# A mixture-of-experts stage whose output bias comes by DMA instead of by a matmul, with the load queue put in another order

## The chip, the cores and the metric

The kernel runs on one core of a Trainium2 chip. A core has a matmul engine (PE, TensorE), a vector engine (DVE, VectorE), an activation engine (ACT, ScalarE), a general engine (POOL, GpSimd), and a fifth instruction stream (SP, SyncE) that does nothing here but wait and issue DMAs. Each engine runs its own instructions in order, and the engines wait for each other by semaphores. The metric is device time in microseconds (us) of one launch.

## The reference

Four layers on 1024 rows of 512 numbers, each added to its input after a layernorm: a graph convolution, a mixture of experts, a Chebyshev graph convolution of eight steps, and a linear layer in fp8. The change touches the second; the third follows it.

```python
weights, selected = jax.lax.top_k(gate_logits, K)          # K = 2 of E = 8 experts
weights = jax.nn.softmax(weights.astype(jnp.float32), axis=-1)
h = jax.nn.relu(jnp.einsum('sbd,edf->sbef', x, W1) + b1)   # 512 -> 256
y = jnp.einsum('sbef,efd->sbed', h, W2) + b2               # 256 -> 512, b2 is 8 x 512
out = jnp.einsum('sbe,sbed->sbd', comb, y)
hs = jax.nn.relu(jnp.einsum('sbd,df->sbf', x, Ws1) + bs1)
shared = jnp.einsum('sbf,fd->sbd', hs, Ws2) + bs2
out = out + 1.0 / K * shared
```

## The kernel before, in words

The mixture of experts computes only the two chosen experts of a row. The 2048 pairs of a row and an expert are sorted by expert and cut into `BLKS` = 23 blocks of 128 rows, each with a single expert. DVE finds which expert a block has (`expert`, and from it `places`, the place of its weights in the buffer `W`), and PE reads that place into a register for each block (`place_of`).

A block b goes through these steps:

- POOL gathers its rows from `x_dram` into `xs` (`gather`, five buffers).
- PE transposes them (`block_turn`), ACT and DVE split the result into a high and a low part (`xb_hi`, `xb_lo`).
- PE computes the hidden layer (`block_hidden`, 13 matmuls), ACT applies relu into `hb`, PE transposes it (`block_hidden_turn`), ACT and DVE split it (`hb_hi`, `hb_lo`).
- PE computes the output (`block_out`): six matmuls of 128x512, and a seventh that adds the expert's bias. Its stationary operand is `picks`, a column that selects the row of the block's expert, and its moving operand `b12`, which holds the biases of all experts.
- DVE copies the bank into the output buffer `yb` (three buffers), and POOL scatters it to `y_dram` (`scatter`), four turns of its own loop behind the gathers until the gathers are at an end.

PE's order in turn b of the block loop is `block_hidden(b)`, `block_turn(b + 2)`, `block_out(b - 1)`, `block_hidden_turn(b)`. DVE's is `xb_lo(b + 2)`, `yb(b - 1)`, `hb_lo(b)`, and in the turns 0 to 4 the two halves of the low part of an expert's weights (`expert_lo`, for experts 3 to 7). ACT's is `hb(b)`, `xb_hi(b + 2)`, `hb_hi(b)`, and in the turns 0 to 3 the high part of an expert's weights (`expert_hi(b + 4)`). In turn 20 ACT also splits the first weights of the Chebyshev layer (`wc_hi` from `wc_raw0`), and stands in its order until they are there.

SP issues the loads in one order: the weights of experts 5 and 7 once the first two blocks are transposed; at 8 finished `block_out` the first half of the count matrix `AT` (4 DMAs of 512 KB), at 17 its second half, at 18 `wc_raw0` (1 MB); and when the last scatters have landed, `mixed`, the block outputs back in the order of the rows (16 DMAs of 256 KB). These are the lines after the loads of the experts:

```python
for part in range(2):
    sp.wait_ge(yb_done, (NB, 2 * NB + 1)[part])
    for k in range(part * NB // 2, (part + 1) * NB // 2):
        sp.dma_start(AT[:, k, :].bitcast(F32), at_dram[:, k, :]).then_inc(at_back, 16)
sp.wait_ge(yb_done, 2 * NB + 2)
sp.dma_start(wc_raw0[:, :, :], wc_in[0].rearrange("(k p) n -> p k n", p=P)).then_inc(wc_ld, 16)
for i in range(YS):
    sp.wait_ge(scattered[i], 16 * ((BLKS - i + YS - 1) // YS))
```

After the block loop PE computes four products of the shared expert, then sums over `AT` for the degrees (which need all of `AT`), then the Chebyshev layer, whose rows come from `mixed` by way of DVE.

## Time and profile before

| | |
|---|---|
| median of 3 runs | 684.96 us (684.69 to 685.69) |
| the profiled execution | 686.26 us |
| its span in the profile | 684.5 us |
| PE busy | 633.3 us, 93% of the span |
| DVE, ACT, POOL busy | 55%, 30%, 27% |
| mean granted TensorE clock | 0.973 |

The span is the stretch from the first to the last instruction of the profiled execution; 1.8 us of its time lie around it. A line number is that of the kernel before; matmuls written by a helper all have line 1453, so that the names of the operands tell them apart.

### The profile page before, as it was taken

The numbers are of one execution on the slowest core, as the hardware profiler recorded it, in microseconds if no ns is written. First come the engines' busy times: TensorE is split into PE (matmuls) and PEld (weight loads), VectorE is DVE, ScalarE is ACT, GpSimd is POOL, SyncE is SP. The second block draws the span as 40 slices with busy tenths as digits, with TensorE's granted clock in tenths as the row PEclk, the third lists the DMA queues.
The fourth block names the chain that finished last, engine by engine and source line by source line (L and its number), as shares of the span: only waits on it lengthen the run. The fifth ranks groups of instructions, "written<-read, shape, count | busy, mean of one in ns | idle before, by whom it ended". The sixth has DMA issues, their size and how long they took to land.

```text
span 684.5 us, 9034 instructions
## 1 busy us (share of the span) xinstructions
PE 633.3 (93%) x3367; PEld 522.9 (76%) x3368; DVE 373.9 (55%) x601; ACT 204.2 (30%) x324; POOL 186.4 (27%) x226
## 2 busy tenths in 40 slices
PE   3799999989999978899999999999999999996945
PEld 2688778868999856788888888888888888885831
DVE  7999477679654468623323422422423423365967
ACT  2466645537333415610111111111111111103241
POOL 5633674136554344120020020020020020025212
PEclk9999999899999998999999999999999999998987
DMA  6031252627474656202001001001010010220006
GB/s 216 33 123 71 89 186 78 230 69 271 143 258 129 256 197 235 92 1 62 0 4 59 1 9 52 0 17 44 0 28 33 0 48 14 70 87 28 16 2 123
DMA packets 28830, 57.75 MB, mean 84 GB/s; under 512 B 3348, under 2 KB 8230, under 8 KB 28664
## 3 DMA queue, kind: packets, MB, share of 16 engines
q1 hardware_dynamic: 24456, 43.86, 18.7%
q0 software_dynamic: 4336, 13.37, 6.4%
q8 instruction: 25, 0.41, 0.3%
q14 instruction: 13, 0.11, 0.1%
HBM read 39.66 MB, written 17.56 MB: 84 GB/s over the span
## 4 chain that ended last, share of the span: by engine, by line
PE 78%; DVE 8%; DMA 4%; issue 4%; ACT 3%; POOL 2%; SPq 0%; DVEq 0%; POOLq 0%; ACTq 0%
PE bank L1453 73%; PE bank L1467 2%; DMA wc_raw<-wc_in 1%; PE bank L1704 1%; DMA bias<-bias_in 1%; DVE oh_rows L969 1%; PE bank L1505 1%; DVE qtmp_x L1373 1%; DVE oh_cols L969 1%; DMA mixed<-y_dram 1%; PE bank L1733 1%; DVE xq L1378 1%; DVE stats L925 1%; ACT xh L720 1%; ACT wc_hi L708 1%
## 5 line engine op out<-in xcount | busy, mean ns | idle before, releaser
L1453 PE MATMUL bank<-c_hi,AT 128*128 128x512 f32 x448 | 176.0, 393 | 0.0
L1453 PE MATMUL bank<-c_lo,AT 128*128 128x512 f32 x448 | 175.5, 392 | 0.0
L708 ACT ACTIVATE c_hi<-b,degs 128x512 fp32r<-128x512 f32 x56 | 40.5, 724 | 259.5 <-DVE b L1290 259.2
L1290 DVE SCALAR_TENSOR_TENSOR b<-bank,degs,b 128x512 f32<-128x512 f32 x56 | 42.0, 750 | 120.9 <-PE bank L1453 116.9
L1453 PE MATMUL bank<-wc_hi,xT_hi 128*128 128x512 f32 x256 | 101.3, 396 | 2.2 <-DVE xT_lo L931 2.0
L1453 PE MATMUL bank<-wc_lo,xT_hi 128*128 128x512 f32 x256 | 100.5, 393 | 0.0
L1453 PE MATMUL bank<-wc_hi,xT_lo 128*128 128x512 f32 x256 | 100.4, 392 | 0.0
L1453 PEld LDWEIGHTS bank<-c_hi,AT 128*128 128x128 f32 x448 | 85.0, 190 | 17.6
L1453 PEld LDWEIGHTS bank<-c_lo,AT 128*128 128x128 f32 x448 | 84.8, 189 | 17.6
L611 POOL TENSOR_TENSOR wc_lo<-wc_raw,wc_hi 128x2048 fp32r<-128x2048 f32 x6 | 27.6, 4606 | 251.2 <-ACT wc_hi L708 251.2
L1285 DVE TENSOR_TENSOR b<-bank,b 128x512 f32<-128x512 f32 x56 | 38.6, 689 | 89.1 <-PE bank L1453 89.0
L1453 PEld LDWEIGHTS bank<-wc_hi,xT_hi 128*128 128x128 f32 x256 | 48.6, 190 | 13.0 <-DVE xT_lo L931 2.5
L1453 PEld LDWEIGHTS bank<-wc_hi,xT_lo 128*128 128x128 f32 x256 | 48.6, 190 | 10.3
L1453 PEld LDWEIGHTS bank<-wc_lo,xT_hi 128*128 128x128 f32 x256 | 48.7, 190 | 10.0
L1248 DVE SCALAR_TENSOR_TENSOR c_lo<-b,degs,c_hi 128x512 fp32r<-128x512 f32 x56 | 41.7, 745 | 5.5 <-ACT c_hi L708 4.7
L604 POOL TENSOR_SCALAR veps<-meanvar 128x1 f32<-128x1 f32 x32 | 18.9, 590 | 82.4 <-DVE meanvar L926 82.1
L1453 PE MATMUL bank<-oh_rows,oh_cols 128*128 128x192 bf16 (+6 forms) x346 | 28.7, 234 | 8.0 <-DVE oh_rows L969 5.2
L1453 PE MATMUL bank<-W,xb_hi 128*128 x184 | 35.8, 292 | 0.1
L1453 PEld LDWEIGHTS bank<-oh_rows,oh_cols 128*128 128x128 bf16 x346 | 24.6, 100 | 12.9 <-DVE oh_rows L969 5.8
L645 POOL DMA_INDIRECT xs<-x_dram,from_row x23 | 24.5, 1067 | 26.0 <-PE bank L1704 21.9
L1453 PE MATMUL bank<-W,hb_hi 128*128 x92 | 30.4, 411 | 1.1 <-DVE hb_lo L1231 1.0
L605 POOL TENSOR_TENSOR rstd<-veps,nhalf 128x1 f32<-128x1 f32 x32 | 28.8, 901 | 2.7
(251 smaller groups left out, 1036.5 us busy)
## 6 DMA issues: line engine op xcount, KB each, us to landing
exp_raw<-w_in SPq DMA_DIRECT2D x16, 512.0 KB, 5.9
wc_raw<-wc_in SPq DMA_DIRECT2D x8, 1024.0 KB, 5.4
at_dram<-at_stage SPq DMA_DIRECT2D x16, 256.0 KB, 2.2
AT<-at_dram SPq DMA_DIRECT2D x8, 512.0 KB, 5.8
mixed<-y_dram SPq DMA_DIRECT2D x16, 256.0 KB, 5.5
x<-x_in SPq DMA_DIRECT2D x8, 256.0 KB, 6.9
x_dram<-xrows SPq DMA_DIRECT2D x8, 256.0 KB, 2.0
x_spill<-x SPq DMA_DIRECT2D x8, 256.0 KB, 4.0
```

What stands on the lines that cost most here:

```text
L604: link(nc.gpsimd.tensor_scalar(veps[:, i, m:m + 1], meanvar[:, i, m, 1:2], EPS, None, ALU.add))
L605: link(nc.gpsimd.tensor_tensor(rstd[:, i, m:m + 1], veps[:, i, m:m + 1], nhalf[:, 0:1], ALU.pow))
L611: nc.gpsimd.tensor_tensor(out_lo, raw, hi.bitcast(F32), ALU.subtract).then_inc(done, 1)
L645: nc.gpsimd.indirect_dma_start(xs[:, b % XS, :], None, x_dram, bass.IndirectOffsetOnAxis(from_row[:, b:b + 1], 0))\
L708: nc.scalar.activation(out_ap, in_ap, ACT.Copy, scale=scale).then_inc(done, 1)
L720: nc.scalar.activation(normed(i, m), rows, ACT.Identity, bias=shift[:, i, m:m + 1], scale=rstd[:, i, m:m + 1]).then_inc(ln_norm, 1)
L969: return nc.vector.tensor_tensor(out[g % 3][:, :, :, :], tiles, j, ALU.is_equal)
L1248: nc.vector.scalar_tensor_tensor(c_lo[i][:, m, :], bs[i][:, m, :], degs[:, DINV1, m:m + 1], c_hi[i][:, m, :].bitcast(F32), ALU.mult, ALU.s ...
L1285: nc.vector.tensor_tensor(bs[i][:, m, :], bank[m % 4][:, :], bs[i][:, m, :], ALU.subtract).then_inc(xw_taken, 1)
L1290: return nc.vector.scalar_tensor_tensor(bs[i][:, m, :], bank[4 + m % banks][:, :], degs[:, factor, m:m + 1], bs[i][:, m, :], ALU.mult, ALU ...
L1453: return nc.tensor.matmul(out_ap, lhsT, rhs, start=start, stop=stop)
L1467: last = nc.tensor.transpose(bank[turn_bank(i, m)][:, k * P:(k + 1) * P], normed(i, m)[:, k * P:(k + 1) * P], ident[:, :])
```

## The change

The matmul that adds the output bias leaves `block_out`. In its place SP reads the expert of a block from a new tile `blk_expert` into a register, and loads that expert's row of `b2` from device memory into all 128 partitions of the block's output buffer (256 KB written). DVE then adds the bank to the buffer where it copied it. `yb` has four buffers instead of three. SP's queue has a new order. The rest of the diff merges semaphores (`off_ready`, `off_row`, `wcol_ready`, `deg1_kept` become higher counts of others), to the same waits.

```diff
-XS, YS = 5, 3
+XS, YS = 5, 4
@@ SP
             sp.wait_ge(rows_stored, 16 * NB)
+
+            def load_bias(b):
+
+                if b >= YS:
+                    sp.wait_ge(scattered[b % YS], 16 * (b // YS))
+                e = sp.value_load(blk_expert[0:1, b:b + 1], min_val=0, max_val=NR - 1)
+                sp.dma_start(yb[:, b % YS, :], b2_in[bass.ds(e, 1), :].rearrange("e n -> (e n)").partition_broadcast(P)).then_inc(bias_ld[b % YS], 16)
+
+            sp.wait_ge(places_ready, 1)
+            for b in range(YS):
+                load_bias(b)
             sp.wait_ge(xb_turned, PARKED)
             sp.wait_ge(exp_hi_done, 4)
             load_expert(5)
             load_expert(7)
+            for b in range(YS, NB + YS):
+                load_bias(b)
...
             for part in range(2):
-                sp.wait_ge(yb_done, (NB, 2 * NB + 1)[part])
+                sp.wait_ge(yb_done, (NB, 2 * NB + 2)[part])
+                if part == 1:
+                    sp.dma_start(wc_raw0[:, :, :], wc_in[0].rearrange("(k p) n -> p k n", p=P)).then_inc(wc_ld, 16)
+                    for b in range(2 * NB + YS - 1, BLKS):
+                        load_bias(b)
                 for k in range(part * NB // 2, (part + 1) * NB // 2):
                     sp.dma_start(AT[:, k, :].bitcast(F32), at_dram[:, k, :]).then_inc(at_back, 16)
-            sp.wait_ge(yb_done, 2 * NB + 2)
-            sp.dma_start(wc_raw0[:, :, :], wc_in[0].rearrange("(k p) n -> p k n", p=P)).then_inc(wc_ld, 16)
-            for i in range(YS):
-                sp.wait_ge(scattered[i], 16 * ((BLKS - i + YS - 1) // YS))
+                if part == 0:
+                    for b in range(NB + YS, 2 * NB + YS - 1):
+                        load_bias(b)
+            for b in range(BLKS - YS, BLKS):
+                sp.wait_ge(scattered[b % YS], 16 * (b // YS + 1))
@@ DVE
+            nc.vector.tensor_copy(blk_expert[:, :], expert[0:1, 0:BLKS])
...
             def block_out(b):
                 dve.wait_ge(yb_done, b + 1)
-                if b >= YS:
-                    dve.wait_ge(scattered[b % YS], 16 * (b // YS))
-                nc.vector.tensor_copy(yb[:, b % YS, :], bank[1 + b % 2][:, :]).then_inc(yb_kept, 1)
+                dve.wait_ge(bias_ld[b % YS], 16 * (b // YS + 1))
+                nc.vector.tensor_tensor(yb[:, b % YS, :], bank[1 + b % 2][:, :], yb[:, b % YS, :], ALU.add).then_inc(yb_kept, 1)
@@ PE, block_out
-                t.append((picks[:, b:b + 1].broadcast_to([BR, P]), b12[:, F:]))
```

On SP, ahead of the loads of experts 5 and 7 (`exp_raw_138` and `exp_raw_140`), there stood one after the other before:

```order
L453 DMA exp_raw_139<-w_in 128x2x512
L453 DMA exp_raw_138<-w_in 128x4x256 [waits exp_hi_done,xb_turned,rows_stored]
L453 DMA exp_raw_138<-w_in 128x2x512
L453 DMA exp_raw_140<-w_in 128x4x256
L453 DMA exp_raw_140<-w_in 128x2x512
```

and now, of which the first four rows come four times:

```order
L494 TENSOR_LOAD blk_expert [waits places_ready,rows_stored]
L494 ISA x2
L495 ISA
L495 DMA yb<-b_in 128x512
...
L451 DMA exp_raw_138<-w_in 128x4x256 [waits exp_hi_done,xb_turned]
L451 DMA exp_raw_138<-w_in 128x2x512
```

So a register load and a DMA of each of the first four blocks stand ahead of the experts' weights.

On SP, around the second half of `AT`, before:

```order
L507 DMA AT<-at_dram 128x1024 [waits yb_done]
L507 DMA AT<-at_dram 128x1024 x3
L509 DMA wc_raw_189<-wc_in 128x4x512 [waits yb_done]
L514 DMA mixed_165<-y_dram 128x512 [waits scattered2,scattered1,scattered0]
```

and now, where the row with `scattered3` is block 19's and the one with `scattered2` block 22's:

```order
L519 DMA wc_raw_190<-wc_in 128x4x512 [waits yb_done]
L494 TENSOR_LOAD blk_expert [waits scattered3]
...
L494 TENSOR_LOAD blk_expert [waits scattered2]
L494 ISA x2
L495 ISA
L495 DMA yb<-b_in 128x512
L523 DMA AT<-at_dram 128x1024 x4
```

The weights moved ahead of the matrix, and the matrix behind the bias of the last block, which waits for the scatter of block 18.

Of the kernel before, what the change touches and what calls it, by code (L numbers as in the profile page):

```python
# [36 lines left out]
P = 128  # L37
# [37 lines left out]
XS, YS = 5, 3  # L75
# [33 lines left out]
def build(nc, x_in, src_in, dst_in, w0_in, bias0_in, wg_in, bg_in, w1_in, b1_in, bs1_in, w2_in, b2_in,  # L109
          wc_in, bias1_in, wf_in, out):  # L110
    ctx = ExitStack()
    with ctx:
# [5 lines left out]
        def sem(name):  # L118
            return ctx.enter_context(nc.semaphore(name))
# [114 lines left out]
        picks = at("picks", [BR, BLKS + 1], F32R, 203.875)  # L234

# [71 lines left out]
        off_ready = sem("off_ready")  # L307
        off_row = sem("off_row")
# [4 lines left out]
        wcol_ready = sem("wcol_ready")  # L313
# [64 lines left out]
        scattered = [sem(f"scattered{i}") for i in range(YS)]  # L378
        shared_done = sem("shared_done")
# [7 lines left out]
        deg1_kept = sem("deg1_kept")  # L387
# [49 lines left out]
        def _(sp):  # L437
# [52 lines left out]
            sp.wait_ge(rows_stored, 16 * NB)  # L490
            sp.wait_ge(xb_turned, PARKED)
            sp.wait_ge(exp_hi_done, 4)
            load_expert(5)
            load_expert(7)  # L494
            def load_cheb(s):  # L495

                sp.wait_ge(wchi_done, s)
                sp.wait_ge(wclo_done, s)
                src = wc_in[s] if isinstance(s, int) else wc_in[bass.ds(s, 1), :, :].rearrange("e a b -> (e a) b")
                sp.dma_start(wc_raw[:, :, :], src.rearrange("(k p) n -> p k n", p=P)).then_inc(wc_ld, 16)  # L500
# [43 lines left out]
        def _(pool):  # L544
# [130 lines left out]
            for m in range(NB):  # L675
                ln_rows(2, m)
                if m == 1:
                    pool.wait_ge(deg1_kept, 1)
                    nc.gpsimd.tensor_tensor(degs[:, DINV1, :], degs[:, DEG1, :], nhalf[:, :], ALU.pow).then_inc(deg1_pow, 1)
# [26 lines left out]
        def _(act):  # L706
# [148 lines left out]
            for m in range(NB + 4):  # L855
                if m < NB:
                    normalise(2, m, x[:, m, :])
                if 1 <= m <= NB:
                    turn_hi(2, m - 1)
                if m >= 4:  # L860
                    act.wait_ge(xw_done, m - 3)
                    copy(bs[0][:, m - 4, :], bank[m % 4][:, :], b_done)
                    if m == 4:
                        act.wait_ge(dinv1_ready, 1)
                    scaled_hi(0, m - 4, 0)
                if m == 4:
                    cheb_hi(1, 1)
# [44 lines left out]
        def _(dve):  # L912
# [38 lines left out]
            nc.vector.tensor_tensor(off[:, 0:1], off[:, 2:3], off[:, 3:4], ALU.max).then_inc(off_ready, 1)  # L951
# [6 lines left out]
            dve.wait_ge(off_row, 1)  # L958
# [44 lines left out]
            def general_path():  # L1003
# [20 lines left out]
                nc.vector.tensor_scalar(wcol[:, 3:4], wcol[:, 3:4], 1.0, None, ALU.max).then_inc(wcol_ready, 1)  # L1024
# [167 lines left out]
            link(nc.vector.tensor_scalar(moved[:, :], expert[0:1, 0:BLKS], float(PARKED), 3.0, ALU.is_ge, ALU.mult))  # L1192
            nc.vector.tensor_tensor(places[:, :], expert[0:1, 0:BLKS], moved[:, :], ALU.add).then_inc(places_ready, 1)
# [59 lines left out]
            for m in range(NB + 5):  # L1253
                if m == 2:
                    dve.wait_ge(deg1_done, 1)
                    nc.vector.tensor_scalar(degs[:, DEG_POS, :], bank[4][:, 0:NB], 0.0, None, ALU.is_gt)
                    nc.vector.tensor_scalar(degs[:, DEG1, :], bank[4][:, 0:NB], 1e-30, None, ALU.max).then_inc(deg1_kept, 1)
# [12 lines left out]
                if m == 3:  # L1270
                    dve.wait_ge(deg1_pow, 1)
                    link(nc.vector.tensor_tensor(degs[:, DINV1, :], degs[:, DINV1, :], degs[:, DEG_POS, :], ALU.mult))
                    nc.vector.tensor_scalar(degs[:, M2_DINV1, :], degs[:, DINV1, :], -2.0, None, ALU.mult)
                    nc.vector.tensor_scalar(degs[:, NEG_DINV1, :], degs[:, DINV1, :], -1.0, None, ALU.mult).then_inc(dinv1_ready, 1)
                    dve.wait_ge(dinv1_ready, 1)
# [175 lines left out]
        def _(pe):  # L1451
# [34 lines left out]
            pe.wait_ge(off_ready, 1)  # L1486
            nc.tensor.transpose(bank[3][0:1, 0:P], off[:, 0:1], ident[:, :]).then_inc(off_row, 1)
# [66 lines left out]
            def general_path():  # L1554
# [3 lines left out]
                pe.wait_ge(wcol_ready, 1)  # L1558
# [177 lines left out]
            def block_out(b, where):  # L1736
# [9 lines left out]
                t.append((picks[:, b:b + 1].broadcast_to([BR, P]), b12[:, F:]))  # L1746
# [49 lines left out]
            def cheb(cast):  # L1796
# [21 lines left out]
                pe.wait_ge(deg1_kept, 1)  # L1818
# [70 lines left out]
```

## Rows read from the trace of the kernel before

**Rows 1.** The page: PE's busy us, share of the span, instructions

```profile
PE 633.3 (93%) x3367; PEld 522.9 (76%) x3368; DVE 373.9 (55%) x601; ACT 204.2 (30%) x324; POOL 186.4 (27%) x226
```

**Rows 2.** Timeline, PE in turns 13 to 15: start us, us, what

```profile
205.45 0.38 PE L1733 MATMUL bank<-ident,hb 128*128 128x128 f32 x2
...
209.03 0.39 PE L1453 MATMUL bank<-b,picks 128*128 128x512 f32 x1
209.26 0.38 PE L1733 MATMUL bank<-ident,hb 128*128 128x128 f32 x2
...
211.38 0.70 PE L1453 MATMUL bank<-W,hb_hi 128*128 x2
```

**Rows 3.** Timeline, DVE in turn 1, and the next turn's first row

```profile
160.00 0.68 DVE L1204 TENSOR_TENSOR xb_lo<-bank,xb_hi 128x512 fp32r<-128x512 f32 x1
160.59 0.67 DVE L1210 COPY yb<-bank 128x512 f32<-128x512 f32 x1
161.19 0.41 DVE L1231 TENSOR_TENSOR hb_lo<-bank,hb_hi 128x256 fp32r<-128x256 f32 x1
...
163.79 0.68 DVE L1204 TENSOR_TENSOR xb_lo<-bank,xb_hi 128x512 fp32r<-128x512 f32 x1
```

**Rows 4.** Busy time of DVE from 156.79 to 176.39 us

```profile
156.79:176.39 19.60, 19.60 (x28) 1.00 0.67 230
```

**Rows 5.** Timeline, DVE and POOL: output of block 13, its scatter

```profile
209.46 0.69 DVE L1210 COPY yb<-bank 128x512 f32<-128x512 f32 x1 [0.29 <-PE bank L1453]
210.10 0.42 DVE L1231 TENSOR_TENSOR hb_lo<-bank,hb_hi 128x256 fp32r<-128x256 f32 x1
...
213.17 0.99 POOL L651 DMA_INDIRECT y_dram<-yb,to_row  x1 [0.30 <-issue]
```

**Rows 6.** Timeline, DVE: the places of the experts

```profile
148.74 0.17 DVE L1193 TENSOR_TENSOR places<-expert,moved 1x23 int32<-1x23 f32 x1
```

**Rows 7.** Timeline, DVE behind its own register load and branch

```profile
12.83 0.69 DVE L925 BATCH_NORM_STATS2 stats<-x 128x6 f32<-128x512 f32 x1 [0.90 <-issue]
```

**Rows 8.** Timeline, SP's queue in turns 17 and 18

```profile
220.90 1.75 SPq L507 DMA_DIRECT2D AT<-at_dram  x4
224.71 0.38 SPq L509 DMA_DIRECT2D wc_raw<-wc_in  x1
```

**Rows 9.** Busy times, granted clock, DMA share and GB/s by stretch

```profile
148.00:153.00 5.00, 4.17 (x21) 2.92 (x20) 4.89 (x12) 0.62 (x2) 3.78 (x5) 1.00 0.53 152
186.60:197.00 10.40, 10.40 (x75) 9.58 (x74) 6.19 (x13) 4.09 (x9) 5.14 (x6) 1.00 0.94 340
260.00:264.50 4.50, 4.42 (x11) 3.48 (x12) 4.29 (x10) 1.63 (x3) 2.23 (x5) 0.50 1.05 393
```

**Rows 10.** Expert 5's second load, issued at 153.4 us, to landing

```profile
DMA to landing us min/median/max: 7.6/7.6/7.6
```

**Rows 11.** Timeline, ACT in turns 1 and 2 of the block loop

```profile
161.02 1.92 ACT L708 ACTIVATE W<-exp_raw 128x2048 fp32r<-128x2048 f32 x1 [0.55 <-DMA exp_raw<-w_in]
...
163.11 0.59 ACT L708 ACTIVATE xb_hi<-bank 128x512 fp32r<-128x512 f32 x1
```

**Rows 12.** DMA issues: KB of each, median us to landing

```profile
bias<-bias_in SPq DMA_DIRECT2D x2, 256.0 KB, 7.1
x_dram<-xrows SPq DMA_DIRECT2D x8, 256.0 KB, 2.0
```

**Rows 13.** The chain that ended last: ACT in turn 20, last scatter

```profile
233.78 1.92 ACT wc_hi L708
...
243.81 2.75 DMA y_dram<-yb,to_row
```

**Rows 14.** Timeline, PE in turn 21, behind ACT's split

```profile
236.01 0.33 PE L1733 MATMUL bank<-ident,hb 128*128 128x128 f32 x1 [0.32 <-ACT hb L835]
```

**Rows 15.** Timeline, PE: the sums over AT

```profile
249.07 3.86 PE L1453 MATMUL bank<-AT,onecol 128*2 128x512 f32 x16
```

**Rows 16.** A scatter issued at 221.87 us, to landing

```profile
DMA to landing us min/median/max: 8.2/8.2/8.2
```

More of the change, by code:

```diff
@@ L234, in build @@
         picks = at("picks", [BR, BLKS + 1], F32R, 203.875)
+        blk_expert = at("blk_expert", [1, BLKS], I32, 203.25)
         xb_hi = at("xb_hi", [P, 2, D], F32R, 32)
@@ L306, in build @@
         idx_kept = sem("idx_kept")
-        off_ready = sem("off_ready")
-        off_row = sem("off_row")
         path_ready = sem("path_ready")
@@ L312, in build @@
         index_rows = sem("index_rows")
-        wcol_ready = sem("wcol_ready")
         tab_ready = sem("tab_ready")
@@ L378, in build @@
         scattered = [sem(f"scattered{i}") for i in range(YS)]
+        bias_ld = [sem(f"bias_ld{i}") for i in range(YS)]
         shared_done = sem("shared_done")
@@ L386, in build @@
         deg1_done = sem("deg1_done")
-        deg1_kept = sem("deg1_kept")
         deg1_pow = sem("deg1_pow")
@@ L677, in _ @@
                 if m == 1:
-                    pool.wait_ge(deg1_kept, 1)
+                    pool.wait_ge(dinv1_ready, 1)
                     nc.gpsimd.tensor_tensor(degs[:, DINV1, :], degs[:, DEG1, :], nhalf[:, :], ALU.pow).then_inc(deg1_pow, 1)
@@ L863, in _ @@
                     if m == 4:
-                        act.wait_ge(dinv1_ready, 1)
+                        act.wait_ge(dinv1_ready, 2)
                     scaled_hi(0, m - 4, 0)
@@ L950, in _ @@
             link(nc.vector.tensor_scalar(off[:, 3:4], off[:, 1:2], -1.0, -float(BELOW), ALU.mult, ALU.add))
-            nc.vector.tensor_tensor(off[:, 0:1], off[:, 2:3], off[:, 3:4], ALU.max).then_inc(off_ready, 1)
+            nc.vector.tensor_tensor(off[:, 0:1], off[:, 2:3], off[:, 3:4], ALU.max).then_inc(idx_rows, 1)
             dve.wait_ge(idx_turned, 1)
@@ L957, in _ @@
             nc.vector.tensor_copy(sT[:, :].rearrange("p (t h) -> p t h", h=2), turned[:, 1, :, :]).then_inc(idx_kept, 1)
-            dve.wait_ge(off_row, 1)
+            dve.wait_ge(idx_turned, 2)
             link(nc.vector.tensor_reduce(offall[:, :], bank[3][0:1, 0:P], AX_X, ALU.max))
@@ L1023, in general_path @@
                 link(nc.vector.tensor_tensor(wcol[:, 3:4], wcol[:, 1:2], wcol[:, 2:3], ALU.subtract))
-                nc.vector.tensor_scalar(wcol[:, 3:4], wcol[:, 3:4], 1.0, None, ALU.max).then_inc(wcol_ready, 1)
+                nc.vector.tensor_scalar(wcol[:, 3:4], wcol[:, 3:4], 1.0, None, ALU.max).then_inc(diag_ready, 1)
                 dve.wait_ge(index_rows, 2)
@@ L1256, in _ @@
                     nc.vector.tensor_scalar(degs[:, DEG_POS, :], bank[4][:, 0:NB], 0.0, None, ALU.is_gt)
-                    nc.vector.tensor_scalar(degs[:, DEG1, :], bank[4][:, 0:NB], 1e-30, None, ALU.max).then_inc(deg1_kept, 1)
+                    nc.vector.tensor_scalar(degs[:, DEG1, :], bank[4][:, 0:NB], 1e-30, None, ALU.max).then_inc(dinv1_ready, 1)
                 if m < NB:
@@ L1274, in _ @@
                     nc.vector.tensor_scalar(degs[:, NEG_DINV1, :], degs[:, DINV1, :], -1.0, None, ALU.mult).then_inc(dinv1_ready, 1)
-                    dve.wait_ge(dinv1_ready, 1)
+                    dve.wait_ge(dinv1_ready, 2)
                 if m >= 5:
@@ L1485, in _ @@
             last.then_inc(idx_turned, 1)
-            pe.wait_ge(off_ready, 1)
-            nc.tensor.transpose(bank[3][0:1, 0:P], off[:, 0:1], ident[:, :]).then_inc(off_row, 1)
+            pe.wait_ge(idx_rows, 3)
+            nc.tensor.transpose(bank[3][0:1, 0:P], off[:, 0:1], ident[:, :]).then_inc(idx_turned, 1)
             def y_block(m):
@@ L1557, in general_path @@
                 mm(bank[3][0:NW, 0:2 * PAIRS], ones_w[:, :], diag[:, :, :], True, True).then_inc(index_rows, 1)
-                pe.wait_ge(wcol_ready, 1)
+                pe.wait_ge(diag_ready, 3)
                 mm(bank[3][0:1, 0:NW + 1], wcol[:, 3:4], tri[:, :], True, True)
@@ L1817, in cheb @@
                         turn(2, m + 2)
-                pe.wait_ge(deg1_kept, 1)
+                pe.wait_ge(dinv1_ready, 1)
                 def step(s, i, final=False):
```

## The prediction

> **What bounds the kernel now.** I read the page first: PE is busy for 93% of the span [rows 1], so a matmul taken off it is worth its length wherever PE is what the stage waits for. So the timeline of PE in the block loop comes next. From one `block_hidden_turn` to the next it is 3.81 us (209.26 - 205.45), with no idle time, and the matmul that adds the bias takes 0.23 us of them (209.26 - 209.03) [rows 2]. The reader should then ask whether PE is alone in being full. In the turns that carry the experts' low parts, DVE is full as well: from 160.00 to 163.79 it makes one turn in 3.79 us [rows 3], and from 156.79 to 176.39 us, five turns, it is busy for all of 19.60 us [rows 4]. So in turns 1 to 5 two engines are bound at once, and only after them PE alone. Behind the loop comes a serial stretch: last output, scatter, loads of `mixed`, DVE; it starts when the last block is done and moves with it.
>
> **The matmuls taken out.** 23 x 0.23 = 5.4 us, if every one were worth its length. Those of blocks 0 to 4 are not: DVE's queue has no gap until `hb_lo(5)`, near 176.8 us (176.39 + 0.41), so PE can come at most 0.2 us earlier there, the distance by which DVE was ahead of it. Blocks 5 to 22 are 18 x 0.233 = 4.2 us, since DVE leaves PE room there: `hb_lo(14)` ends at 210.52 and PE uses it at 211.38, 0.86 us later [rows 2, 5]. The missing matmul stands ahead of DVE's two operations, so it doesn't shorten that room.
>
> **DVE's add for its copy.** The copy takes 0.60 us from start to start, and `xb_lo`, a subtraction of the same size from a bank and a buffer, 0.59 [rows 3]. Nothing. The new copy of 23 numbers stands in the small operations before DVE's full stretch: 0.1 us, and it moves that stretch: -0.1 us.
>
> **The first four biases, ahead of experts 5 and 7.** This is what I expect to cost. No row shows a register load on SP. The nearest is DVE's own at the start, with its branch: 0.90 us of idle time [rows 7]; from below it is 0, and from above I take twice that row, 1.8 us. I take 0.9, since it is the same instruction from the same memory, and 0.45 for the issue (1.75 us for four [rows 8]). Then SP has issued the four by 149.1 + 4 x 1.35 = 154.5 us, counted from `places`, ready at 148.91 [rows 6] and now 0.1 to 0.2 later, and the first load of expert 5 goes out 1.5 us later than before (153.0, one issue ahead of the second at 153.4). It also finds up to 1 MB of biases ahead of it in the same queue. The DMA engines move 340 GB/s when full, and moved 152 from 148 to 153 us [rows 9]; so some of that fits into what was idle, and I put 0.5 us on top: expert 5 lands 2.0 us later than the 161.0 us of before (153.4 + 7.6 [rows 10]). ACT already waits for just this load: it starts `expert_hi(5)` at 161.02 after 0.55 us of idle time, and behind it in its queue are `hb(2)` and `xb_hi(4)`, which ends at 163.70 [rows 11]; DVE starts `xb_lo(4)` at 163.79 [rows 3]. Room 0.09 us. DVE is full, so it never gets the delay back before 176.8 us: -1.9 us. Bounds: if all of the biases fit into idle time and the register load is free, 0; if the register load costs 1.8 us, SP is at 158.1 and the delay is some 5 us less what the emptier queue gives back, say -4.
>
> By the Trainium skill (DMA: Bandwidth & Descriptors, Latency and other measured facts) a tensor_load has a floor of about 600 ns. With that SP would be ready for expert 5 at 153.3 us instead of 154.5, and the sum would be up to 1.2 us better; no row here shows which of the two holds on SP.
>
> **The other biases.** From an output to its scatter is 3.7 us in the loop (209.46 to 213.17 [rows 5]), a scatter alone lands in 2.75 [rows 13], the register load and issue take 1.35, and a bias of 256 KB I put at 2.3, near the 2.0 of a plain store of that size [rows 12]. That is 10.1 us, and the buffer is wanted again four turns later, 4 x 3.58 = 14.3 us. 4.2 us of room, and 0.86 more before PE notices. Only block 12 is tight: its load stands behind the first half of `AT`, whose 2 MB kept the DMA engines at 0.94 for 10.4 us [rows 9]. In the new order that half goes out some 8 us (3.7 + 2.75 + 1.35) after block 7's output, so it drains when block 12's output is due, within 1 us. I charge 0.2 us, with 0 and 1.5 as bounds.
>
> **`wc_raw0` ahead of `AT`.** Before, `AT` went out at 220.90 and the weights at 224.71 [rows 8], behind 2 MB, and ACT could only split them from 233.78 to 235.70 [rows 13]; its `hb(21)` came late and PE idled 0.32 us before the transposes at 236.01 [rows 14]. With the weights first, they land before ACT comes to them, and its 1.9 us fit beside PE: 0.3 us by that row, and I take 0.5, since the matmuls behind the idle time also start without overlap.
>
> **`AT` behind the last bias.** The second half now waits for the scatter of block 18. On the old scale block 17's output is done at 224.71 [rows 8], block 18's 3.8 us later, then come 1.0 to the scatter, 2.75 to its landing and 1.35 for SP: `AT` goes out at 233.6. 2 MB take up to 10.4 us [rows 9], to 244.0; the sums over `AT` start at 249.07 [rows 15], drawn in to 247.7 by four shorter turns and the stall. 3.7 us of room: nothing. But `AT` now runs beside the last scatters. One beside it before took 8.2 us [rows 16] where the last one took 2.75 [rows 13], and the last one is on the serial stretch. Its issue, at 243.81, is drawn in to 242.4, up to 1.6 us ahead of `AT`'s end: -0.5 us, with 0 and -5.4 (8.2 - 2.75) as bounds.
>
> **The sum.** 4.2 + 0.2 - 0.1 - 1.9 - 0.2 + 0.5 - 0.5 = 2.2 us. The profiled execution took 686.26 us, 1.76 more than its span; it would take 684.1. It lies 1.3 us above the median of the runs, so against the median of 684.96 the forecast is 682.8 us.
>
> **The rivals.**
>
> *The early biases are free* (for it: the DMA share was 0.53 from 148 to 153 us [rows 9]; against it: ACT waited for that very load). Then 4.2 + 0.2 - 0.1 - 0.2 + 0.5 - 0.5 = 4.1 us, 680.9.
>
> *The early delay is double.* Register loads near 1.8 us, or gathers of blocks 1 to 3 late beside the biases: -4 for -1.9, 0.1 us of gain, 684.9. For it: the gathers share the DMA engines with the biases. Against it: the nearest row for a register load is 0.90 us.
>
> *The last scatter waits for `AT`.* Place: block 22's scatter and the loads of `mixed` behind it. It decides once `AT`'s end falls more than 2 us behind that scatter's issue; then it costs up to 5.4 us and the kernel is 0 to 3 us slower: 685 to 687.7, at the middle 686.5. Against it: the two times I work out differ by 1 to 2 us only. This is the one on the other side.
>
> *A broadcast load is slow.* The two such loads before took 7.1 us in the median [rows 12], both behind much larger ones. If that were their own time, the cycle of a buffer would be 3.7 + 2.75 + 1.35 + 7.1 = 14.9 us against 14.3 wanted and 0.86 of room: just even, 683. Only beyond that does each turn grow; at 9 us the cycle is 16.8 us, 4.2 per turn where I have 3.58, over some ten turns 6 us, and the time 688.
>
> *The slow clock behind the loop moves.* PE runs at half of full speed (1.2 GHz) from 260.0 to 264.5 us, after it was short of work behind the loop [rows 9]. If the shifted stretch meets it otherwise, 1 us either way.
>
> **How the numbers follow.** Forecast as above 0.42 (range of its own 681.6 to 684.0); free 0.18; double 0.15; last scatter 0.12; slow broadcast 0.06; clock 0.07. A measurement of this kernel tells about 0.2%, 1.37 us. Faster by more takes most of the forecast (0.37), the free case and a part of the clock's: 0.6. The double case, a fifth of the forecast and the low end of the others make 0.26 within 0.2%. Slower holds the upper part of the last scatter and slow broadcasts: 0.14. The range reaches from a little below the free case to the lower half of the last scatter's: 680.2 to 686.0.
>
> **What would show it.** PE's turns of 3.58 us from block 5 on, and still 3.8 before; ACT's split of expert 5 near 163 us; `xb_lo(4)` late by the same; no idle time of ACT ahead of `wc_hi`; DVE never waiting for a bias but at block 12; the last scatter landing within 3.5 us. It is wrong if SP's register loads are much shorter or longer than 0.9 us, if the turns before block 5 shorten too, or if `mixed` waits for `AT`.

## The result, and the profile after

The changed kernel is slower, by some 2%. Its median is 700.51 us over four runs (698.67 to 701.29), that of the kernel before 685.32 us over the runs beside it (684.69 to 685.69): a ratio of 1.021 with an interval of 1.019 to 1.023. Forecast were 682.8 us and a range up to 686.0. The profiled execution took 701.29 us with a span of 699.5 us, 15.0 us more than before.

The page of the changed kernel, sections 1 and 6: busy us, share of the span, instructions of each engine, and the new loads with their KB and median us to landing.

```profile
PE 635.3 (91%) x3344; PEld 524.0 (75%) x3345; DVE 374.4 (54%) x602; ACT 204.4 (29%) x324; POOL 186.1 (27%) x226
...
yb<-b_in SPq DMA_DIRECT2D x23, 256.0 KB, 4.3
```

PE has its 23 matmuls less, as against [rows 1], and yet is busy for 2 us more, in a span 15 us longer. Both come from stalls: PE stands still, and then runs at a lower clock. To find them, take the start of the output operation of each block (`yb` on DVE) in both traces and look at the distances:

| stretch | before, us | after, us | difference |
|---|---|---|---|
| start of the program to output 0 | 160.59 | 162.13 | +1.54 |
| output 0 to 5 | 18.37 | 27.13 | +8.76 |
| output 5 to 11 | 22.88 | 21.52 | -1.36 |
| output 11 to 12 | 3.81 | 9.47 | +5.66 |
| output 12 to 22 | 37.19 | 35.46 | -1.73 |
| output 22 to the first load of `mixed` | 4.17 | 6.50 | +2.33 |

These make +15.2; what follows gives 0.2 back. Of the first line, 1.1 us is there before any load of the change is issued: the granted clock from 17 to 34 us was 0.80 instead of 0.90. Of the twelve kernels below eight show 0.80 there, e1 among them, in which only a matmul of the block loop is left out, and four show 0.90. So it isn't put down to the change.

**The stall at the first experts.** The timeline of ACT after: start us, us, what, and in brackets the idle time before it and what ended it.

```profile
169.80 1.91 ACT L725 ACTIVATE W<-exp_raw 128x2048 fp32r<-128x2048 f32 x1 [7.48 <-DMA exp_raw<-w_in]
171.62 0.37 ACT L852 ACTIVATE hb<-bank 128x256 f32<-128x256 f32 x1
171.88 0.59 ACT L725 ACTIVATE xb_hi<-bank 128x512 fp32r<-128x512 f32 x1
```

It is the split of [rows 11], 8.8 us later, with 7.48 us of idle time where there were 0.55. SP's queue around it, and the chain that ended last:

```profile
151.11 4.11 SPq L495 DMA_DIRECT2D yb<-b_in  x4
155.33 3.49 SPq L451 DMA_DIRECT2D exp_raw<-w_in  x4
```

```profile
151.52 0.28 SPq L494
152.24 0.36 SPq L495
...
155.77 14.01 DMA exp_raw<-w_in
169.80 1.91 ACT W L725
```

The second load of expert 5 is issued at 155.77, 2.4 us later than before: 1.1 from the start, 1.3 from SP's own work. It then needs 14.0 us to land, 6.4 more than the 7.6 of [rows 10]; together that is the 8.8. SP's part was nearly forecast; the landing was not. The windows of the kernel after say why (columns: us, busy time of PE, PEld, DVE, ACT, POOL, granted clock, DMA share, GB/s):

```profile
153.00:158.00 5.00, 3.47 (x23) 2.66 (x23) 5.00 (x6) 1.56 (x4) 3.82 (x4) 1.00 0.84 246
158.00:166.00 8.00, 7.27 (x49) 6.32 (x48) 7.14 (x10) 3.51 (x6) 4.37 (x4) 1.00 1.03 346
166.00:170.00 4.00, 0.00 (x0) 0.00 (x0) 0.00 (x0) 0.20 (x1) 0.41 (x1) 0.70 0.90 333
170.00:174.00 4.00, 1.97 (x9) 1.97 (x10) 1.50 (x3) 3.71 (x5) 0.00 (x0) 0.50 0.24 66
174.00:178.00 4.00, 4.00 (x17) 3.63 (x16) 3.08 (x4) 1.93 (x3) 1.07 (x2) 0.52 0.08 23
```

The DMA engines work on through PE's standstill (165.3 to 172.0) until the load is there, and behind it PE runs at half of full speed (1.2 GHz) up to about 178 us. Because of that, the turn from output 1 to 2 takes 5.39 us (173.11 to 178.50) where it took 3.80. The same windows of the kernel before, which I had not looked at when I forecast:

```profile
153.00:158.00 5.00, 4.76 (x37) 4.30 (x37) 5.00 (x7) 3.59 (x6) 3.90 (x4) 1.00 0.83 251
158.00:166.00 8.00, 8.00 (x54) 7.25 (x55) 8.00 (x11) 5.95 (x9) 3.90 (x3) 1.00 0.99 355
```

From 158 to 166 us there was no room at all. The 1 MB of new loads has to be added in front: at 355 GB/s that is up to 3.0 us, less what fits into the 0.17 that was free from 153 to 158.

**The stall at block 12.** DVE, the chain and SP in the kernel after:

```profile
213.61 0.69 DVE L1222 TENSOR_TENSOR xb_lo<-bank,xb_hi 128x512 fp32r<-128x512 f32 x1 [1.77 <-ACT xb_hi L725]
220.25 0.69 DVE L1227 TENSOR_TENSOR yb<-bank,yb 128x512 f32<-128x512 f32 x1 [5.94 <-DMA yb<-b_in]
```

```profile
205.66 2.41 SPq L523 DMA_DIRECT2D AT<-at_dram  x4
208.83 25.50 SPq L495 DMA_DIRECT2D yb<-b_in  x7
```

```profile
208.83 11.32 DMA yb<-b_in
220.25 0.69 DVE yb L1227
```

The bias of block 12 is issued behind the four pieces of `AT`. It lands 11.3 us later, and DVE has waited 5.94 us for it. From 205.6 to 220.2 us the DMA share is 0.97.

**The end.** The chain: the last scatter lands 5.45 us after its issue, where [rows 13] had 2.75, beside the second half of `AT`, which SP issued at 248.80 and whose pieces land between 255.2 and 261.5.

```profile
256.68 5.45 DMA y_dram<-yb,to_row
```

**What came in.** Away from the stalls a turn takes 3.58 us (239.35 to 242.93 below), 0.23 less than the 3.81 of [rows 2], and ACT's `wc_hi` has no idle time before it:

```profile
239.35 0.69 DVE L1227 TENSOR_TENSOR yb<-bank,yb 128x512 f32<-128x512 f32 x1
242.93 0.69 DVE L1227 TENSOR_TENSOR yb<-bank,yb 128x512 f32<-128x512 f32 x1
...
247.02 1.91 ACT L725 ACTIVATE wc_hi<-wc_raw 128x2048 fp32r<-128x2048 f32 x1
```

### The profile page after: what moved, and what is told of

The parts are those of the page before. It is cut to its first block, busy times and chain, and to the rows that moved or that the text cites. A ratio compares the mean times of both kernels' runs of the same rounds, so it can differ in the third digit from the quotient of the medians.

```text
span 699.5 us, 9132 instructions
## 1 busy us (share of the span) xinstructions
PE 635.3 (91%) x3344; PEld 524.0 (75%) x3345; DVE 374.4 (54%) x602; ACT 204.4 (29%) x324; POOL 186.1 (27%) x226
## 4 chain that ended last, share of the span: by engine, by line
PE 74%; DVE 8%; DMA 7%; issue 4%; ACT 3%; POOL 2%; SPq 1%; DVEq 0%; POOLq 0%; ACTq 0%
PE bank L1470 69%; DMA exp_raw<-w_in 2%; DMA yb<-b_in 2%; PE bank L1484 2%; DMA y_dram<-yb,to_row 1%; DMA bias<-bias_in 1%; PE bank L1522 1%; DVE oh_rows L986 1%; PE bank L1721 1%; DMA mixed<-y_dram 1%; DVE qtmp_x L1390 1%; DVE oh_cols L986 1%; DVE xq L1395 1%; DVE stats L942 1%; ACT xh L737 1%
## 5 line engine op out<-in xcount | busy, mean ns | idle before, releaser
L1470 PE MATMUL bank<-W,xb_hi 128*128 x184 | 37.4, 301 | 0.2 <-issue 0.2
L1470 PE MATMUL bank<-W,hb_hi 128*128 x92 | 32.1, 431 | 5.9 <-DVE hb_lo L1248 5.9
L1222 DVE TENSOR_TENSOR xb_lo<-bank,xb_hi 128x512 fp32r<-128x512 f32 x23 | 15.8, 688 | 31.1 <-ACT xb_hi L725 31.1
```

The costliest lines, as they stand in the source:

```text
L1222: nc.vector.tensor_tensor(xb_lo[:, b % 2, :], bank[6 + b % 2][:, :], xb_hi[:, b % 2, :].bitcast(F32), ALU.subtract).then_inc(xb_lo_done, 1)
L1470: return nc.tensor.matmul(out_ap, lhsT, rhs, start=start, stop=stop)
```

## The experiments

Twelve kernels ran, on three chips. A ratio is against the kernel before in the same batch on the same chip, so differences below some 0.5% between batches are not read.

### e1: only the matmul taken out

The kernel before without the bias matmul; the bias of the output is missing.

```
-                t.append((picks[:, b:b + 1].broadcast_to([BR, P]), b12[:, F:]))
```

> The kernel before, with the 23 matmuls of the output bias left out and nothing else changed (the bias is missing from the output). The prediction's own term: the matmuls of blocks 5 to 22 are worth 0.23 us each and those of blocks 0 to 4 only 0.2 us together, since DVE is full there: 4.4 us less than the kernel before, about 680.9. Rival: PE alone counts and all 23 are worth their length: 5.4 us less, 679.9, and the first turns are 3.58 us long. Second rival: the removal frees nothing because the chain is tied elsewhere: within 1 us of the kernel before.

682.56 us against 686.33, a ratio of 0.995 (0.993 to 0.997): 3.6 us gained by the ratio (2.1 to 5.1 by its interval), 0.8 less than the 4.4 of my sum, and no wait for a bias. DVE's timeline shows where the matmul is worth nothing and from where on it pays:

```profile
169.88 0.68 DVE L1210 COPY yb<-bank 128x512 f32<-128x512 f32 x1
173.67 0.68 DVE L1210 COPY yb<-bank 128x512 f32<-128x512 f32 x1
177.47 0.68 DVE L1210 COPY yb<-bank 128x512 f32<-128x512 f32 x1
180.29 0.69 DVE L1210 COPY yb<-bank 128x512 f32<-128x512 f32 x1 [0.24 <-PE bank L1453]
183.88 0.69 DVE L1210 COPY yb<-bank 128x512 f32<-128x512 f32 x1
```

3.80 us a turn up to block 4, bound by DVE, and 3.59 from block 5, bound by PE. Part of the gain is lost because the turns draw ahead of the load of `wc_raw`, which is still behind `AT` in this kernel (ACT's timeline, then PE's):

```profile
232.54 1.91 ACT L708 ACTIVATE wc_hi<-wc_raw 128x2048 fp32r<-128x2048 f32 x1 [1.43 <-DMA wc_raw<-wc_in]
```

```profile
234.78 0.44 PE L1733 MATMUL bank<-ident,hb 128*128 128x128 f32 x2 [1.16 <-ACT hb L835]
```

PE idles 1.16 us there where it idled 0.32 [rows 14]: that is the 0.8 us missing from the sum.

### e6: all of the change but the bytes

After, with loads of 2 KB into one partition; DVE copies as before and the bias is missing. Register loads, waits, issues and order are those of the change.

```
-sp.dma_start(yb[:, b % YS, :], b2_in[bass.ds(e, 1), :] ... .partition_broadcast(P))
+sp.dma_start(yb[0:1, b % YS, :], b2_in[bass.ds(e, 1), :])
```

> The changed kernel, with each bias load cut to one partition (2 KB instead of 256 KB) and DVE copying the bank as before (the bias is missing from the output); register loads, waits and the order of SP's queue are those of the changed kernel. Theory A, bytes: every loss is gone and the time is that without the bias matmul, 682.5, or up to 1 us less for the weights loaded ahead of AT. Theory D, SP's register loads and its waits in order cost by themselves: above 686.

683.86 us against 685.83, a ratio of 0.997 (0.995 to 0.998). Without the bytes the loss is gone, though the time is 1.4 us above the 682.5 expected. Output 0 to 5 takes 18.61 us, near the 18.37 of before; expert 5's second load goes out late (156.28) but lands in 6.7 us, and is split at 163.01, 2.0 us later than before, of which the start is 1.2. So the four register loads and SP's order by themselves cost expert 5 less than 1 us. What costs is what the loads move. Block 12 waits 0.60 us: its 2 KB, issued at 200.35 behind `AT`, are there only at 206.17, so the place in the queue makes even a tiny load late.

### e2: the same bytes, not a broadcast

After, with each 256 KB read from 128 different rows of the input instead of one row 128 times; the bias is wrong.

```
-b2_in[bass.ds(e, 1), :].rearrange("e n -> (e n)").partition_broadcast(P)
+x_in.rearrange("(e p) n -> e p n", p=P)[bass.ds(e, 1), :, :] ...
```

> The changed kernel, with each bias load replaced by a load of the same 256 KB from 128 different rows of x instead of 128 times the same 2 KB row (the bias in the output is wrong by that). Theory A, bytes in the queue: the loads cost by their size and by what stands behind them, so the time stays that of the changed kernel, 700.5 within 1 us, expert 5 lands near 170 us and block 12 waits some 6 us. Theory B, reading one row 128 times is slow: expert 5 lands at 165 us or before, and the time falls to 694 or less.

690.36 us against 686.33, a ratio of 1.007 (1.003 to 1.010). Time and the early split (at 165 or before, 694 or less) are as theory B had them; block 12's wait is as theory A had it. The two stalls part here (ACT's timeline, the chain, then DVE's timeline):

```profile
164.51 1.91 ACT L725 ACTIVATE W<-exp_raw 128x2048 fp32r<-128x2048 f32 x1 [3.98 <-DMA exp_raw<-w_in]
```

```profile
154.77 9.72 DMA exp_raw<-w_in
```

```profile
213.71 0.69 DVE L1227 TENSOR_TENSOR yb<-bank,yb 128x512 f32<-128x512 f32 x1 [6.04 <-DMA yb<-x_in]
```

Expert 5 is split 3.5 us late instead of 8.8. Of these 3.5, SP's later issue (154.77 for 153.4) is 1.4, and only 2.1 are the landing, 9.7 us for 7.6; that fits the bound of 3.0 worked out above. The landing of expert 5's second load, by the traces of all kernels with four bias loads ahead of it:

| kernel | what the four loads move | issued at | us to landing |
|---|---|---|---|
| before | nothing | 153.4 | 7.6 |
| e6 | 2 KB each | 156.28 | 6.7 |
| e2 | 256 KB, plain rows of the input | 154.77 | 9.7 |
| e8 (below) | 256 KB, plain rows of a table | 155.56 | 11.5 |
| e4 (below) | 256 KB, broadcast | 155.26 | 12.0 |
| e10 (below) | 256 KB, broadcast | 155.59 | 12.1 |
| the change | 256 KB, broadcast | 155.77 | 14.0 |

So the bytes cost 2.1 us in e2, and the broadcasts 2.3 to 4.3 more than that. How much of it comes from the rows being repeated stays open, since e8's plain rows take 1.8 more as well. Block 12 waits about as long as with broadcasts. Its load lands in 9.89 us instead of 11.32, but goes out 13.7 us behind output 7 instead of 12.4, so that the kind of load counts for little there.

### e12: four loads of each kind alone

The kernel before, with eight more loads near the start, where SP's queue holds nothing else: four broadcasts, and when they have landed, four plain ones. The semaphore increments are left out below.

```
+for i in range(4):
+    sp.dma_start(probe[:, i, :], b2_in[0, :].partition_broadcast(P))
+sp.wait_ge(probed, 64)
+for i in range(4):
+    sp.dma_start(probe[:, i, :], x_in[i * P:(i + 1) * P, :])
```

> The kernel before, with eight extra loads of 256 KB into an unused buffer while the DMA engines are idle near the start: four of them broadcast one 2 KB row of b2 to 128 partitions, and behind their landing four load 128 different rows of x. Only their times to landing are of interest. Theory B, reading one row is slow even alone: the four broadcasts take clearly longer than the four plain loads, 6 us or more against 4. If it is slow only beside other traffic, both sets take 4 to 5 us, within 0.5 us of each other.

The issues in SP's queue, and the list of DMA issues (KB each, median us to landing):

```profile
13.90 1.75 SPq L452 DMA_DIRECT2D probe<-b_in  x4
21.97 1.75 SPq L455 DMA_DIRECT2D probe<-x_in  x4
```

```profile
probe<-b_in SPq DMA_DIRECT2D x4, 256.0 KB, 5.5
probe<-x_in SPq DMA_DIRECT2D x4, 256.0 KB, 3.4
```

The broadcasts take 3.9, 5.0, 6.0 and 6.7 us from issue to landing, the plain ones 2.6, 3.0, 3.7 and 4.0. The first megabyte is there 8.0 us after its first issue, the second after 5.3. Landings of broadcasts lie 1.4 us apart, some 190 GB/s; plain ones 0.9, some 290 GB/s. The forecast had 2.3 us for a broadcast. Over the two stretches the DMA engines moved 132 and 201 GB/s in all, little more than these loads, so nothing else disturbed them.

### e3 and e4: each stall by order alone

e3 puts only bias 0 ahead of expert 5, bias 1 between experts 5 and 7, and biases 2 and 3 behind them. e4 leaves the start and deals the eight pieces of `AT` out: one behind each of the biases 11 to 14, one behind 20 and 21, two behind 22, and the weights behind bias 19.

```
 sp.wait_ge(places_ready, 1)
-for b in range(YS):
-    load_bias(b)
+load_bias(0)
...
 load_expert(5)
+load_bias(1)
 load_expert(7)
+for b in range(2, YS):
+    load_bias(b)
```

```
+for b in range(YS, BLKS):
+    load_bias(b)
+    if b in (11, 12, 13, 14):
+        load_at(b - 11)
...
+    if b >= 20:
+        load_at(b - 16)
```

> The changed kernel, with only the bias of block 0 ahead of expert 5's weights; block 1's follows expert 5, those of blocks 2 and 3 follow expert 7. Theory A, the bytes ahead of expert 5 in SP's queue: it lands near 163 us (256 KB ahead instead of 1 MB), the early loss of 9 us falls to 2 or 3, and the time to 694. Against it, if the traffic of the biases anywhere in that stretch is what counts (gathers and experts together are bound by the DMA engines' total), expert 5 gains little, expert 7 and the gathers lose, and the time stays above 698.

> The changed kernel, with the first half of AT spread over the biases of blocks 12 to 15 (one DMA of 512 KB behind each of the biases 11 to 14) and the second half over the last ones (behind 20, 21, 22). Theory A, 2 MB in one piece ahead of block 12's bias in the same queue: DVE's wait of 5.9 us at block 12 is gone, and with it a stretch of slow clock behind it, and the last scatter lands in about 4 us instead of 5.45: 7 to 9 us less than the changed kernel, 692 to 693. Theory C, the DMA engines are short of time in all of the loop: the wait is spread over blocks 12 to 16 instead, and the time stays above 697.

e3: 693.24 us, ratio 1.013 (1.008 to 1.017). Expert 5 is split at 162.45, and output 0 to 5 takes 18.62 us; block 12 waits 6.33. So the early stall is cured by order alone. e4: 692.63 us, ratio 1.011 (1.007 to 1.015). The time is the one of theory A, but the waits are those of theory C: the one wait of 5.94 us is now three that add up to the same 5.94 (blocks 13 to 15, below), and two more stand at the end, 1.21 us at block 21 and 3.24 at block 22. In short pieces they cost less: against turns of 3.59 us, the outputs 11 to 16 lose 2.4 us, where the change loses 7.0 from output 11 to 14. The two at the end give 3.3 us back, and the last scatter gains 2.7. The start is nearly as bad as in the change (output 0 to 5: 25.18 us).

```profile
162.45 1.92 ACT L727 ACTIVATE W<-exp_raw 128x2048 fp32r<-128x2048 f32 x1 [0.94 <-DMA exp_raw<-w_in]
```

```profile
217.27 0.69 DVE L1228 TENSOR_TENSOR yb<-bank,yb 128x512 f32<-128x512 f32 x1 [1.77 <-DMA yb<-b_in]
221.04 0.69 DVE L1228 TENSOR_TENSOR yb<-bank,yb 128x512 f32<-128x512 f32 x1 [1.96 <-DMA yb<-b_in]
225.90 0.69 DVE L1228 TENSOR_TENSOR yb<-bank,yb 128x512 f32<-128x512 f32 x1 [2.21 <-DMA yb<-b_in]
```

### e5: both orders

> The changed kernel with both new orders at once: one bias instead of four ahead of expert 5, and AT spread one DMA at a time between the biases. If the two losses are apart, they add: 700.5 less 7.3 and less 7.9 is about 685.5, within 1.5 us of the kernel before. If they are one and the same shortage of DMA time, the second brings little: above 689.

The edits of e3 and e4 together. 685.50 us against 685.83, a ratio of 0.999 (0.998 to 1.000), and 685.5 was expected: the savings add, and the change is back at no difference. Waits of 0.3 to 2.6 us at blocks 12 to 15, 21 and 22 still eat the gain.

### e7: the weights ahead of the second half of `AT`, alone

```
 for part in range(2):
-    sp.wait_ge(yb_done, (NB, 2 * NB + 1)[part])
+    sp.wait_ge(yb_done, (NB, 2 * NB + 2)[part])
+    if part == 1:
+        sp.dma_start(wc_raw0[:, :, :], ...)
```

> The kernel before, with only wc_raw0 issued ahead of the second half of AT, both at 18 finished outputs instead of 17 and 18. The prediction's term: ACT no longer waits for the weights in turn 20 and PE not for ACT in turn 21: 0.3 to 0.6 us less than the kernel before. Rival: AT, one turn later, now lands beside the last scatters, and the gain is given back: within 0.2 us or slower.

On the kernel before: 685.46 us against 685.83, a ratio of 1.000 (0.998 to 1.001), which tells nothing from no change. The trace is finer than that: output 22 starts at 242.26 instead of 242.84, and `mixed` is loaded 0.58 us earlier; 0.08 of that is there at output 0. ACT has no wait ahead of the split:

```profile
232.85 1.91 ACT L708 ACTIVATE wc_hi<-wc_raw 128x2048 fp32r<-128x2048 f32 x1
```

### e10: the first half of `AT` from another queue

After, with the first four pieces of `AT` issued by ACT in turn 11, so that nothing stands ahead of block 12's bias in SP's queue.

```
+if b == 11:
+    act.wait_ge(yb_done, NB)
+    for k in range(NB // 2):
+        nc.scalar.dma_start(AT[:, k, :] ..., at_dram[:, k, :]).then_inc(at_back, 16)
```

> The changed kernel, with the first half of AT issued by ACT in turn 11 instead of by SP behind block 11's bias; all else in place. Theory A1, the order within SP's queue: block 12's bias no longer stands behind 2 MB, DVE's wait of 6 us there falls to 2 or less, and the time by 5 us or more, to 695. Theory A2, the DMA engines' total: the wait stays near 5 us whichever queue the matrix comes from, and the time above 698.

694.65 us, a ratio of 1.012 (1.010 to 1.015). The wait moves by a block and shrinks from 5.94 to 4.58 us:

```profile
219.57 0.69 DVE L1233 TENSOR_TENSOR yb<-bank,yb 128x512 f32<-128x512 f32 x1 [4.58 <-DMA yb<-b_in]
```

The time fits theory A1, the order within SP's queue (695); the wait nearly fits theory A2, the DMA engines' total (5 us). The trace shows that both are at work. Block 12's bias now goes out at 204.67, beside the first piece of `AT`, lands in 5.9 us, and nobody waits for it: that wait was the place in the queue. But block 13's bias can't go out until the scatter of block 9 has freed the buffer, and that scatter, in POOL's queue beside `AT` in ACT's, takes 8.07 us; the bias behind it takes 6.27 (the chain):

```profile
204.40 8.07 DMA y_dram<-yb,to_row
...
213.21 6.27 DMA yb<-b_in
```

That wait is the work of the DMA engines, whichever queue it comes from. The Trainium skill says so too (DMA: Bandwidth & Descriptors, Issuing engines are not separate DMA queues): transfers from different engines' queues run on the same 16 DMA engines and interleave. The 8.07 us of this scatter agree with it. The second wait was hidden in the change: there the same scatter took 8.6 us, and block 13's bias landed at 221.6 (216.88 and 4.7), 3.7 us after the 217.9 at which the output would have been due without the stall. The start of this trace was different as well (output 0 to 5: 24.31 us, with the code of the change), so part of the time saved isn't this edit's.

### e8: the broadcast made once

After, with a table in DRAM of each expert's bias row 128 times (eight loads, 2 MB, at the program's start); each later load is a plain one.

```
+b2_rep = nc.dram_tensor("b2_rep", [NR, P, D], F32, kind="Internal").ap()
+for e in range(NR):
+    sp.dma_start(b2_rep[e, :, :], b2_in[e, :].partition_broadcast(P))
-b2_in[bass.ds(e, 1), :].rearrange("e n -> (e n)").partition_broadcast(P)
+b2_rep[bass.ds(e, 1), :, :].rearrange("e p n -> (e p) n")
```

> The changed kernel, with b2 written 128 times into a table in device memory at the start, by 8 DMAs of 256 KB while the DMA engines are idle, and each bias loaded from 128 different rows of it; the output is the right one. Theory B, reading one 2 KB row 128 times is slow: the time is that with the rows of x as the source, 690.4 within 2 us. If something else about x as a source made that run fast, it stays near 700.

693.54 us against 685.83, a ratio of 1.009 (1.006 to 1.012). Block 12 waits 3.67 us. The time is some 3 us above e2's, which it was expected to meet within 2. Expert 5 is split at 167.06 us, between e2's 164.5 and the 169.8 of the change, and hardly before the 167.3 and 167.7 that e4 and e10 have with broadcasts; I can't say why it isn't nearer to e2, which moves the same bytes as plain rows. So in place this kernel doesn't confirm that repeating the row is what costs; alone, e12 shows it.

### e9 and e11: `AT` dealt out more widely, then with the table

e9 is e5 with the pieces of `AT` behind biases 11, 13, 15, 17 and 19 to 22, and the weights behind 18. e11 is e9 with the table of e8.

```
-if b in (11, 12, 13, 14):
-    load_at(b - 11)
+if b in (11, 13, 15, 17):
+    load_at((b - 11) // 2)
```

> As the kernel with both new orders (one bias ahead of expert 5, AT in pieces), but with the pieces of AT's first half two turns apart instead of one (behind the biases 11, 13, 15 and 17), wc_raw0 behind bias 18, and the second half behind the biases 19 to 22. The waits of blocks 13 to 15, 5.7 us there, should fall to 1 or 2; the weights and the end of AT stay near the last scatters. 682 to 684. If the DMA engines have no room left at all, the waits only move: 685.5 again.

> The same, with the biases loaded from the table of 128 copies. With one bias ahead of expert 5 the single row costs less than it did, and the waits left are smaller: 0 to 2 us less than without the table, 681.5 to 683. The kernel without the bias matmul and without any load, 682.5, is about the bound.

e9: 684.52 us against 685.78, a ratio of 0.999 (0.997 to 1.001), nine small waits of 0.2 to 1.4 us. That is 0.5 above the 682 to 684 expected; blocks 13 to 15 wait 1.4 us in all, where they waited 5.7 in e5. e11: **681.24 us** (679.69 to 683.48), a ratio of 0.993 (0.992 to 0.995). It is faster than both kernels, 4.5 us below the kernel before, and shows what the idea is worth when its bytes find room. It isn't the matmul alone: the weights ahead of `AT` are in it too. Nor is it known how much of its 3.3 us on e9 is the table, since the start differs again (output 0 at 160.71 for 161.47). Two waits are left, and expert 5 is split with no idle time before it:

```profile
179.35 0.69 DVE L1234 TENSOR_TENSOR yb<-bank,yb 128x512 f32<-128x512 f32 x1 [0.88 <-DMA yb<-b_rep]
187.37 0.69 DVE L1234 TENSOR_TENSOR yb<-bank,yb 128x512 f32<-128x512 f32 x1 [1.52 <-DMA yb<-b_rep]
```

```profile
160.24 1.91 ACT L732 ACTIVATE W<-exp_raw 128x2048 fp32r<-128x2048 f32 x1
```

## Why the prediction was wrong

Most places were right: where a wait would come, and what would come in. But the forecast was a gain and the result a loss, since the terms for what the new bytes cost were far too small, three times over: ahead of expert 5, behind `AT`, and at the last scatter. And no term held the slow clock behind a stall.

**Matmuls taken out, +4.2 and +0.2: right, in kind and nearly in size.** Turns of 3.59 us from block 5 and 3.80 before it, in e1. In the change itself 1.36 us came in between outputs 5 and 11 and 1.73 between 12 and 22. The last holds what the earlier `wc_raw0` gives, and is net of two turns of 4.12 and 4.22 us behind the stall at block 12, where the clock was lower: 1.2 us given back, which no term held.

**The copy of 23 numbers and DVE's add for its copy, -0.1 and 0: nothing here speaks against them.** In [rows 3]'s turn the add takes the copy's 0.68 us and the next operation follows after 0.60.

**The first four biases, -1.9: this is the step that failed.** Output 0 to 5 lost 8.8 us. The first part, SP's own time, was nearly right: issues lay 1.3 us apart (151.11 to 154.89, three steps) where I had 1.35, and expert 5 went out 1.3 us later beyond the start's 1.1, where I had 1.5. By the Trainium skill's floor of about 600 ns for a tensor_load (DMA: Bandwidth & Descriptors, Latency and other measured facts) a step would be 1.05 us with my 0.45 for the issue. This trace lies a little above that: the gap between the end of one issue and the start of the next is 0.77 us twice and 1.18 once (152.60 to 153.78), and it holds the address arithmetic as well as the register load.

What failed is the step "I put 0.5 us on top", for up to 1 MB in front of expert 5. The landing took 6.4 us longer. I had taken the free half of the DMA engines from 148 to 153 us for room. The biases are issued from 151.1 on, and then the engines were at 0.83 and 0.99 in the kernel before. As plain rows the megabyte cost 2.1 us of landing (e2), four times my 0.5. As a broadcast it cost some 4.5 in e4 and e10, whose code there is that of the change, and 6.4 in the change. e12 has the same direction with nothing else in the queue, 8.0 us for 5.3. My 2.3 us for a bias load rested on a plain store; it is 3.9. On top comes the clock: PE stood still for 6.77 us, and the turn of 5.39 us behind it is another 1.6, for which I had nothing.

Its upper bound, "say -4", failed too, because it was made from the register load alone, the part that was right, and not from the bytes. A bound of 8.0 us could not be had from a row, but 1 MB / 340 GB/s = 3.1 us could, and with it the sum would have been near zero.

**Block 12 behind `AT`, -0.2 (bound -1.5): the second term that failed.** It was -5.7. I had the place and the condition, and dropped the time. `AT`'s first half went out 9.2 us after block 7's output (196.44 to 205.66) where I had 8, since that block's scatter landed in 4.26 us instead of 2.75. Its last piece landed at 218.8: 13.1 us for 2 MB where I took 10.4, since gathers, a scatter and the bias share the engines. The output of block 12 was due at 214.3. And the load of the bias itself, 2.3 us by my own price, was never added behind `AT`: with it alone the term would have been near 2.5. The kind of load has little part in it (e2). Two things make it: the place in SP's queue, without which block 12 waits for nothing, and the share of the DMA engines, by which block 13 then waits 4.58 us (e10). Dealing the pieces out splits the wait (e4, e5) and shrinks it when they lie further apart (e9).

**`wc_raw0` ahead of `AT`, +0.5: right on the kernel before.** 0.58 us by the trace of e7, and no idle time of ACT in the change. With the matmul out it is worth more, up to the 1.16 us that PE idles in e1; I had left out that the shorter turns make this wait longer.

**The last scatter beside `AT`, -0.5: too small, within its bounds.** 5.45 us to landing for 2.75, and 2.3 us in all. `AT` went out 5.9 us after output 18 (242.93 to 248.80) where I had 5.1, and needed 12.7 us instead of 10.4; so it ended 4.8 us behind the scatter's issue, and not the 1.6 that I worked out. That is the condition of the rival "the last scatter waits for `AT`" (more than 2 us); it came true, at half of its price of 5.4. In e4, where the last pieces of `AT` are issued from 244.81 on, 8 us ahead of the scatter, it lands in 2.78.

The sum of the terms as they turned out, by the table, is +1.4 +1.7 (turns) -8.8 -5.7 -2.3, with -1.5 for the start: -15.2 us. No rival held all of this. "The early delay is double" had the place and half the size; "a broadcast load is slow" had the kind of cost but asked only whether a buffer's cycle of 14.3 us still closes, not what stands behind the load in the queue. "The last scatter waits for `AT`" had its own 2.3 us and neither of the large stalls.

## What to carry to other kernels

Ahead of a transfer that someone already waits for, allow for a new one its bytes over the full rate of the DMA engines, and more for a broadcast, unless the stretch in which it will run, not the one before its issue, has a low share; read that window first. A small matmul taken off PE in exchange for 256 KB of loading per block is a good trade only when each load is dealt out into such gaps, and a block of 2 MB is split into pieces between them (e11). Moving the 2 MB to another engine's queue doesn't do it, since scatters and loads beside them stay slow (e10). And a stall is paid twice, once as the wait and once as the slow clock behind it.

## What the hardware showed

- A broadcast of one 2 KB row of DRAM to 128 partitions is slower than 128 different rows: 3.9 us against 2.6 for one alone, 1 MB in 8.0 us against 5.3 (e12).
- After a standstill of 6.77 us PE ran at 1.2 GHz (granted clock 0.50) until about 178 us, some 6 us, and the turn behind it took 5.4 us instead of 3.8 (173.11 to 178.50); behind block 12's wait, 4.88 us of idle time on PE, the granted clock was 0.71 over 8 us.
- A scatter of GpSimd's queue beside 2 MB in SP's landed in 5.45 us instead of 2.75, although it was issued 6 us behind them; one issued just ahead of 2 MB in ACT's queue took 8.07 (e10).

Open is why the early delay differs between kernels with the same code there (expert 5 split at 169.80 in the change, 167.27 in e4, 167.70 in e10), what a broadcast costs more than plain rows beside other traffic (e8 against e2), and why e8's single times spread from 688.0 to 693.9 us.
